# Attention and feed-forward kernel on one core: the scales of the normalising copied into plain rows, and side work of the second sequence and of the repeated sequences put in another order

## The chip, the core and the metric

The kernel runs on one core of a Trainium2 chip. The metric is the device time in microseconds (us) of one execution. Three executions of the kernel before give a median of 845.23 us (844.14 to 845.76). A further execution was profiled. About 0.2% of the time (1.7 us) is what a measurement of this kernel can tell from no change.

The engines are PE (TensorE, matmuls), DVE (VectorE), ACT (ScalarE), POOL (GpSimd) and SP (SyncE), which here only issues the transfers between DRAM and the on-chip memory, in a fixed order.

## The reference

Eight sequences of 512 rows by 512 features. Each is normalised, and the normalised rows go into an attention-like block and a feed-forward block with weights of which only the sign counts; both results and the input are added.

```python
def _layernorm(x, axis=-1, eps=1e-05):
    m = jnp.mean(x, axis=axis, keepdims=True)
    v = jnp.var(x, axis=axis, keepdims=True)
    return (x - m) / jnp.sqrt(v + eps)
...
        Xn = _layernorm(X, gamma, beta)
        QKV = Xn @ W_in + b_in
        Q, K, V = jnp.split(QKV, 3, axis=-1)
        K = _rotary(K, ROT_DIM)
        V = _rotary(V, ROT_DIM)
        A = jnp.sum(_cos_sim(K) * _cos_sim(V), axis=-2)
        A = (1.0 - IDENTITY_WEIGHT) * A + IDENTITY_WEIGHT
        Y = A[:, None, :] * Q
        Y = Y @ W_out + b_out
        return Y + X
...
        up_w = ste_sign(up_weight)
        down_w = ste_sign(down_weight)
        hidden = jnp.einsum('bsd,hd->bsh', x, up_w) * up_scale
        hidden = jax.nn.relu(hidden)
        out = jnp.einsum('bsh,dh->bsd', hidden, down_w) * down_scale
        return out * output_scale
    x = L0_attn_X
    xn = _layernorm(x, axis=-1)
    x = x + _L0_attn_ref(xn, ...) + _L0_ffn_ref(xn, ...)
```

## The kernel before

**Stages.** The eight sequences are worked one after the other. Sequence 0 and sequence 1 ("the second sequence") are written out as `plain_sequence`; sequences 2 to 6 are one loop body (`sequence(b, False)`, five repetitions) and sequence 7 is the same body without the preparation of a next one. Each engine has its own program, and semaphores join them. Every product is split into a high and a low part in the engine's fast format, so one product takes two or three matmuls.

**A plain sequence.** PE makes keys and values and then runs a loop over c = 0 to 17: `up_proj(c)` (8 matmuls of 512 columns, L1709 and L1710) for the 16 blocks of the hidden layer, and two steps behind it `down_proj(c - 2)` (8 matmuls, L1721 and L1722). I call them up(c) and down(c). Between them ACT's `relu(c)` (L833, L834) and DVE's `hidden_lo(c)` (L1249) make the block's high and low parts. The queries and the output projection follow. ACT, DVE and SP run loops over the same c, in which side work is placed by hand: "at c = 9" means behind what the engine does for block c = 9.

**Side work of the second sequence.** It prepares for the quicker scheme of the later ones, in which seven products stand for eight.
- *Sign chunks.* up(c) reads its sign weights from a ring of four slots. `plain_up` (L422) loads chunk c + 4 once up(c) is through.
- *Sums.* POOL's `up_sums(j)` (L677 to L682, four operations) adds and subtracts the chunks 2j and 2j + 1, and SP's `keep_up_sums(j)` (L401, three transfers) writes the result to DRAM. There is one buffer, so `up_sums(j + 1)` waits until the transfers of `keep_up_sums(j)` have landed. SP stands still in `keep_up_sums(j)` until POOL is through.
- *Weight quarters.* `raw_quarter(half, i)` (L417) loads a quarter of the weights, ACT's `scaled_value(half)` (L767) scales one of them in place, DVE's `weight_quarter` (L1186) combines them, and `weights_hi` and `weights_lo` split the result.
- *Next normalising.* `load_rows` loads the rows of the next sequence, DVE takes their statistics, `next_scales` makes mean and scale of each row, SP's `store_scales` (L479) writes them to DRAM and `spread_scales` (L483) reads them back to all partitions, 512 KB into `kvb[:, 0]`. There they lie interleaved, with eight numbers of four bytes for each q. DVE's `normalise_cols(k)` (L1051, L1052) subtracts the mean and multiplies by the scale, for the four chunks k of `xz`, and reads them at a step of 32 bytes.
- *Residual.* `residual(r)` (L1256, L1258) prepares row block r of the output.

**The repeated sequences.** Here a pair of hidden blocks (j = 0 to 7) takes seven `up_product`s (4 matmuls of 256 columns each, L1663 and L1664) and four `down_half`s. Products 1, 6, 7 and 4 run up one region X of PSUM, and ACT's `snapshot` (L855) must copy it out before the next of them starts. Behind the down work of an odd block stand, without a break, the products 1, 2, 5 and 6 of the next pair: sixteen matmuls. Product 5 waits for DVE's `join_12` (L1129) of the pair before, and product 6 for `snapshot(j + 1, 1)`. ACT does for each pair, in order: two snapshots, `even_high`, `hidden_hi` of the even and of the odd block (L878), `snapshot(j + 1, 1)`. DVE does `join_22`, side work (`behind_join`), `join_12`, two `summed_lo` (L1160), `join_11`, side work (`behind_split`). Both functions are called once for each j.

## Time and profile before

| | us |
|---|---|
| median of three runs | 845.23 (844.14 to 845.76) |
| the profiled execution | 843.14 |
| its span, first to last instruction | 841.3 |
| PE busy | 817.8 (97%) |
| DVE busy | 629.6 (75%) |
| ACT busy | 344.5 (41%) |
| POOL busy | 173.8 (21%) |
| the 16 transfer engines, share busy on queue 1 | 51.2% |

The span is what the trace shows; 1.8 us of the execution lie around it. PE's share is near the whole, but the share is a mean: a plain matmul stretch and a stretch with waits stand in it together. A wait of PE names what ended it. A duration in these views is that of one instruction; instructions of one engine overlap by about a tenth of a microsecond, so that two in a row take less than the sum.

### The profile page before, as it was taken

To read this page: it belongs to the slowest core of one execution; us is meant where nothing else is said; L and a number is where in the kernel's file an instruction comes from. 1 tells how busy PE (TensorE), PEld (TensorE's weight loads), DVE (VectorE), ACT (ScalarE), POOL (GpSimd) and SP (SyncE) were. 2 spreads that over 40 slices of the span, in tenths; PEclk is the share of its full clock that TensorE was granted. 3 is DMA by queue.
4 is the path that set the end of the run, shared out by engine and by line. 5 is a ranking of instruction groups with operands and counts; after the bars stand their busy time and mean duration, and the time that the engine had idled before them with its cause. 6 is when DMAs were issued, how large, how long until landed. Compare 5 with 4: busy or idle time off the path is not lost.

```text
span 841.3 us, 13895 instructions
## 1 busy us (share of the span) xinstructions
PE 817.8 (97%) x4206; PEld 691.3 (82%) x4206; DVE 629.6 (75%) x1211; ACT 344.5 (41%) x697; POOL 173.8 (21%) x194
## 2 busy tenths in 40 slices
PE   8999999897999999999999999999999999999998
PEld 6788888775888988889888888888888888888886
DVE  7964858678868877697877978679776788868634
ACT  4665324332415434254333534244451543415432
POOL 3478004433213011220202202031021200212000
PEclk9999999999999999999999999999999999999999
DMA  7397535575126861277523783238823478135621
GB/s 278 102 337 239 187 113 225 176 234 197 61 91 193 253 196 60 94 231 251 161 63 103 238 268 102 101 91 253 263 68 101 142 235 264 34 118 163 187 91 51
DMA packets 81174, 139.14 MB, mean 165 GB/s; under 512 B 9952, under 2 KB 19296, under 8 KB 81120
## 3 DMA queue, kind: packets, MB, share of 16 engines
q1 hardware_dynamic: 81120, 138.55, 51.2%
q8 instruction: 17, 0.28, 0.1%
q14 instruction: 37, 0.30, 0.1%
HBM read 116.47 MB, written 22.05 MB: 165 GB/s over the span
## 4 chain that ended last, share of the span: by engine, by line
PE 74%; DVE 9%; DMA 7%; issue 5%; ACT 2%; POOL 1%; SPq 1%; DVEq 0%; ACTq 0%; POOLq 0%
PE bank L1523 8%; PE bank L1522 8%; PE bank L1521 8%; PE bank L1676 7%; PE bank L1675 7%; PE bank L1663 7%; PE bank L1664 6%; PE bank L1578 5%; PE bank L1579 4%; PE bank L1580 4%; DMA kvb<-row_scales 3%; DMA row_scales<-nxt 2%; PE bank L1721 2%; PE bank L1722 2%; PE bank L1709 2%
## 5 line engine op out<-in xcount | busy, mean ns | idle before, releaser
L1676 PE MATMUL bank<-down_ring,hid_lo 128*128 128x512 f32 x384 | 150.8, 393 | 0.0
L1675 PE MATMUL bank<-down_ring,hid_hi 128*128 128x512 f32 x384 | 150.3, 391 | 0.0
L1663 PE MATMUL bank<-sz_hi,up_ring 128*128 128x256 f32 x384 | 101.9, 291 | 6.4 <-ACT snap L855 3.2
L855 ACT ACTIVATE snap<-bank,uscale_c 128x256 f32<-128x256 f32 x144 | 68.1, 473 | 93.4 <-PE bank L1664 92.9
L820 ACT ACTIVATE junk<-kvb 128x512 bf16<-128x512 f32 x64 | 40.2, 629 | 143.0 <-DVE kvb L1092 113.1
L1664 PE MATMUL bank<-sz_lo,up_ring 128*128 128x256 f32 x384 | 98.7, 282 | 0.0
L1129 DVE SCALAR_TENSOR_TENSOR full<-bank,uscale_c,snap 128x256 f32<-128x256 f32 x144 | 68.6, 480 | 27.1 <-ACT snap L855 18.5
L1663 PEld LDWEIGHTS bank<-sz_hi,up_ring 128*128 128x128 f32 x384 | 72.7, 189 | 17.7 <-ACT snap L855 5.5
L1676 PEld LDWEIGHTS bank<-down_ring,hid_lo 128*128 128x128 f32 x384 | 72.4, 189 | 11.0
L1675 PEld LDWEIGHTS bank<-down_ring,hid_hi 128*128 128x128 f32 x384 | 72.5, 189 | 10.6
L1160 DVE SCALAR_TENSOR_TENSOR hid_lo<-full,hid_hi 128x512 fp32r<-128x512 f32 x96 | 66.9, 719 | 14.4 <-ACT hid_hi L878 14.3
L1664 PEld LDWEIGHTS bank<-sz_lo,up_ring 128*128 128x128 f32 x384 | 73.1, 190 | 1.3
L1663 PE MATMUL bank<-zt_hi,up_ring 128*128 128x256 f32 x288 | 73.4, 283 | 0.1
L1664 PE MATMUL bank<-zt_lo,up_ring 128*128 128x256 f32 x288 | 73.1, 282 | 0.0
L878 ACT ACTIVATE hid_hi<-full 128x512 fp32r<-128x512 f32 x96 | 57.8, 627 | 26.9 <-DVE full L1129 20.6
L652 POOL TENSOR_TENSOR prod<-kvb 128x128 f32<-128x128 f32 x32 | 16.4, 514 | 248.0 <-DVE kvb L1092 191.5
L659 POOL TENSOR_TENSOR turned<-prod,rot 128x512 f32<-128x512 f32 x32 | 43.1, 1347 | 83.9 <-DVE prod L1173 77.0
L1663 PEld LDWEIGHTS bank<-zt_hi,up_ring 128*128 128x128 f32 x288 | 54.2, 188 | 4.8 <-issue 0.8
L1664 PEld LDWEIGHTS bank<-zt_lo,up_ring 128*128 128x128 f32 x288 | 54.6, 189 | 3.3
L865 ACT ACTIVATE full<-bank,uscale_c 128x256 f32<-128x256 f32 x48 | 22.7, 474 | 77.0 <-PE bank L1664 67.1
L847 ACT ACTIVATE full<-bank,acol 128x512 f32<-128x512 f32 x32 | 25.0, 781 | 71.3 <-PE bank L1676 36.0
L690 POOL TENSOR_TENSOR kvb<-xz 128x512 f32<-128x512 f32 x6 | 8.1, 1350 | 218.5 <-DVE xz L1052 210.9
(220 smaller groups left out, 1984.7 us busy)
## 6 DMA issues: line engine op xcount, KB each, us to landing
up_ring<-up_store SPq DMA_DIRECT2D x150, 256.0 KB, 3.0
down_ring<-down_store SPq DMA_DIRECT2D x96, 256.0 KB, 3.0
res<-in_x SPq DMA_DIRECT2D x8, 1024.0 KB, 5.4
out<-res SPq DMA_DIRECT2D x32, 256.0 KB, 2.0
xz<-in_x SPq DMA_DIRECT2D x24, 256.0 KB, 3.7
xz<-in_x_cols SPq DMA_DIRECT2D x6, 1024.0 KB, 5.4
up_ring<-up_store SPq DMA_DIRECT2D x48, 128.0 KB, 2.5
xz<-in_up SPq DMA_DIRECT2D x16, 256.0 KB, 3.8
```

Source lines behind the costliest of these rows:

```text
L659: nc.gpsimd.tensor_tensor(turned[:].rearrange("p (a c) i -> p a c i", a=2), prod[:, 0:4, :].rearrange("p (a c) i -> p a c i", a=2), rot[:, ...
L855: nc.scalar.activation(snap[:, i - 1, :], X, ACT.Copy, scale=uscale_c[:, c:c + 1]).then_inc(snapped, 1)
L878: nc.scalar.activation(hid_hi[:, c % HID_SLOTS, :], full[:, c % 2, :], ACT.Relu).then_inc(relu_set, 1)
L1129: nc.vector.scalar_tensor_tensor(out=rows(full[:, c % 2, :]), in0=region, scalar=uscale_c[:, c:c + 1], in1=snap[:, i - 1, :], op0=ALU.mult ...
L1160: nc.vector.scalar_tensor_tensor(out=hid_lo[:, c % HID_SLOTS, :], in0=full[:, c % 2, :], scalar=0.0, in1=hid_hi[:, c % HID_SLOTS, :].bitca ...
L1521: mm(dst, l_hi, r_hi, start=(k == 0), stop=False)
L1522: mm(dst, l_lo, r_hi, start=False, stop=False)
L1523: return mm(dst, l_hi, r_lo, start=False, stop=(k == K - 1))
L1663: mm(region, sign, hi, start=(p in (1, 5, 2) and k == 0), stop=False, skip_group_check=True)
L1664: last = mm(region, sign, lo, start=False, stop=(k == 1), skip_group_check=True)
L1675: mm(banks[r][:], hid_hi[:, c % HID_SLOTS, s], sign, start=(c == 0), stop=False)
L1676: last = mm(banks[r][:], hid_lo[:, c % HID_SLOTS, s], sign, start=False, stop=(c == H - 1))
```

## The change

Two rows of 2 KB per partition that already exist, `acc_r` and `turned`, take plain copies of mean and scale; ACT makes them (`plain_rows`, two ACTIVATE instructions), and DVE normalises from them, over whole rows without a stride. That holds for the second sequence and the repeated ones; in sequence 0 nothing is changed. In the second sequence SP loads the last weight quarter and the next rows at c = 1 ahead of its wait for the sums, and each odd sign chunk ahead of that wait; weight quarters of the second half, their scaling, the scales' transfers behind them, residual and normalising are placed at later c. In the repeated sequences `residual(0)` goes from j = 2 to j = 5, `residual(1)` and `residual(2)` follow, and the first `normalise_cols` comes one place later.

```diff
+            def plain_rows(b, a):
+
+                act.wait_ge(row_scales_in, b * 16 + 16)
+                strided = kvb[:, 0].rearrange("p a (q e) -> p (a q) e", e=2 * R)[:, :, a * R:(a + 1) * R]
+                nc.scalar.activation((scale_rows, mean_rows)[a].rearrange("p (r q) -> p r q", r=R),
+                                     strided.rearrange("p q r -> p r q"), ACT.Copy).then_inc(plain_set, 1)
...
@@ SP, second sequence
-                        if c % 2 and c < H - 1:
-                            keep_up_sums((c + 1) // 2)
+                        if c == 1:
+                            raw_quarter(0, 3)
+                            load_rows(b)
                         if RING <= c < KEEP:
                             sp.wait_ge(up_mm, b * H + (c + 1))
                             plain_up(c + RING)
+                        if c % 2 and c < H - 1:
+                            keep_up_sums((c + 1) // 2)
...
-                        if c == 2:
-                            raw_quarter(0, 3)
-                            load_rows(b)
-                        if 7 <= c < 9:
-                            raw_quarter(1, 2 * (c - 7))
-                            raw_quarter(1, 2 * (c - 7) + 1)
+                        if 8 <= c < 10:
+                            raw_quarter(1, 2 * (c - 8))
+                            raw_quarter(1, 2 * (c - 8) + 1)
@@ ACT, second sequence
-                        if c == 9:
+                        if c == 10:
                             scaled_value(1)
+                        if c == 11:
+                            plain_rows(b, 1)
+                            plain_rows(b, 0)
@@ ACT, repeated sequences
                     hidden_hi(b, 2 * j)
+                    if j == 6 and not last:
+                        plain_rows(b, 1)
                     hidden_hi(b, 2 * j + 1)
                     if j + 1 < PAIRS:
                         snapshot(b, j + 1, 1)
+                    if j == 6 and not last:
+                        plain_rows(b, 0)
@@ DVE, normalise_cols
+                else:
+                    scale, mean, chunk = scale_rows, mean_rows, xz[:, k, :]
...
+                if not first and k == 0:
+                    dve.wait_ge(plain_set, b * 2)
@@ DVE, second sequence
                         if 6 <= c < 8:
-                            weights_lo(0, 2 * (c - 6))
-                            weights_lo(0, 2 * (c - 6) + 1)
-                        if 10 <= c < 14:
-                            weight_quarter(1, c - 10)
-                        if c == 14:
-                            weights_lo(1, 0)
-                            weights_lo(1, 1)
-                        if c == 15:
-                            weights_lo(1, 2)
+                            weights_lo(0, c - 6)
+                        if c == 8:
+                            weights_lo(0, 2)
+                            weights_lo(0, 3)
+                        if 14 <= c < 16:
+                            weights_lo(1, c - 14)
...
-                    if not first and 10 <= c < 14:
-                        normalise_cols(base, b, c - 10, False)
+                    if not first and 12 <= c < 16:
+                        normalise_cols(base, b, c - 12, False)
...
-                    if not first and 8 <= c < 10:
-                        residual(base, b, 2 * (c - 8))
-                        residual(base, b, 2 * (c - 8) + 1)
+                    if not first and c == 9:
+                        residual(base, b, 0)
+                        residual(base, b, 1)
+                    if not first and 10 <= c < 12:
+                        residual(base, b, c - 8)
+                    if not first and 10 <= c < 14:
+                        weight_quarter(1, c - 10)
@@ DVE, behind_join
                 if j == 2:
                     products(base, b, 3, 1)
-                    residual(base, b, 0)
...
-                    residual(base, b, 1)
-                if j >= 6 and not last:
-                    normalise_cols(base, b, 2 * (j - 6), False)
+                    residual(base, b, 0)
+                if j == 6:
+                    residual(base, b, 2)
+                if j == 7 and not last:
+                    normalise_cols(base, b, 1, False)
@@ DVE, behind_split
                 if j == 5:
-                    residual(base, b, 2)
-                if j >= 6 and not last:
-                    normalise_cols(base, b, 2 * (j - 6) + 1, False)
+                    residual(base, b, 1)
+                if j == 6 and not last:
+                    normalise_cols(base, b, 0, False)
+                if j == 7 and not last:
+                    normalise_cols(base, b, 2, False)
+                    normalise_cols(base, b, 3, False)
```

SP in the second sequence, c = 1 and c = 2, before. `win_hi` and `win_lo` to `up_store` are the three transfers of one `keep_up_sums`; `prod<-in_w_in` is `raw_quarter(0, 3)`, and `in_x` is `load_rows`.

```order
L401 DMA up_store<-win_hi 128x512
L401 DMA up_store<-win_lo 128x256 x2
L406 DMA down_store<-sz_hi 128x512 x2
L417 DMA prod<-in_w_in 128x512
L454 DMA kvb<-in_x 128x512 x2
L454 DMA turned<-in_x 128x512
L454 DMA acc_r<-in_x 128x512
```

The same place in the changed kernel:

```order
L421 DMA prod<-in_w_in 128x512
L458 DMA kvb<-in_x 128x512 x2
L458 DMA turned<-in_x 128x512
L458 DMA acc_r<-in_x 128x512
L405 DMA up_store<-win_hi 128x512
L405 DMA up_store<-win_lo 128x256 x2
L410 DMA down_store<-sz_hi 128x512 x2
```

The quarter and the four row loads now stand ahead of the first wait for sums in the loop, its stores and two `sz_hi` stores.

SP in the second sequence, c = 4 and c = 5, before. `up_ring` is a sign chunk, 8 from `up_store` and 9 from `odd_store`; between them are the stores of the sums of j = 3.

```order
L422 DMA up_ring<-up_store 128x512
L406 DMA down_store<-sz_lo 128x512
L401 DMA up_store<-win_hi 128x512
L401 DMA up_store<-win_lo 128x256 x2
L422 DMA up_ring<-odd_store 128x512
L406 DMA down_store<-sz_lo 128x512
```

The same place in the changed kernel:

```order
L426 DMA up_ring<-up_store 128x512
L410 DMA down_store<-sz_lo 128x512
L426 DMA up_ring<-odd_store 128x512
L405 DMA up_store<-win_hi 128x512
L405 DMA up_store<-win_lo 128x256 x2
L410 DMA down_store<-sz_lo 128x512
```

Chunk 9 stands ahead of the wait for those sums, chunk 8 has kept its place; the chunks 11, 13 and 15 move in the same way at c = 7, 9 and 11.

ACT in the second sequence, before, from `relu(9)` (the first two rows) to `relu(12)`. The row `kvb<-kvb,gamma_c` is `scaled_value(1)`.

```order
L833 ACTIVATE full<-bank,uscale_c 128x512
L834 ACTIVATE hid_hi<-bank,uscale_c 128x512
L767 ACTIVATE kvb<-kvb,gamma_c 128x512
L833 ACTIVATE full<-bank,uscale_c 128x512
L834 ACTIVATE hid_hi<-bank,uscale_c 128x512
L833 ACTIVATE full<-bank,uscale_c 128x512
L834 ACTIVATE hid_hi<-bank,uscale_c 128x512
L833 ACTIVATE full<-bank,uscale_c 128x512
L834 ACTIVATE hid_hi<-bank,uscale_c 128x512
```

The changed kernel, from `relu(10)` to `relu(12)`:

```order
L844 ACTIVATE full<-bank,uscale_c 128x512
L845 ACTIVATE hid_hi<-bank,uscale_c 128x512
L771 ACTIVATE kvb<-kvb,gamma_c 128x512
L844 ACTIVATE full<-bank,uscale_c 128x512
L845 ACTIVATE hid_hi<-bank,uscale_c 128x512
L833 ACTIVATE acc_r<-kvb 128x512
L833 ACTIVATE turned<-kvb 128x512
L844 ACTIVATE full<-bank,uscale_c 128x512
L845 ACTIVATE hid_hi<-bank,uscale_c 128x512
```

The scaling now stands behind `relu(10)`, and the two copies out of `kvb` stand between `relu(11)` and `relu(12)`.

ACT in the loop body at j = 6, before, from `even_high(6)` to `snapshot(7, 1)` (REGISTER_ALU rows work out a count to wait for):

```order
L865 ACTIVATE full<-bank,uscale_c 128x256
L872 REGISTER_ALU
L873 REGISTER_ALU
L878 ACTIVATE hid_hi<-full 128x512
L875 REGISTER_ALU
L877 REGISTER_ALU
L878 ACTIVATE hid_hi<-full 128x512
L854 REGISTER_ALU
L855 ACTIVATE snap<-bank,uscale_c 128x256
```

The same place in the changed kernel, up to the second copy, behind which `snapshot(7, 2)` follows:

```order
L876 ACTIVATE full<-bank,uscale_c 128x256
L883 REGISTER_ALU
L884 REGISTER_ALU
L889 ACTIVATE hid_hi<-full 128x512
L831 REGISTER_ALU
L833 ACTIVATE acc_r<-kvb 128x512
L886 REGISTER_ALU
L888 REGISTER_ALU
L889 ACTIVATE hid_hi<-full 128x512
L865 REGISTER_ALU
L866 ACTIVATE snap<-bank,uscale_c 128x256
L833 ACTIVATE turned<-kvb 128x512
```

One copy stands between the two `hidden_hi`, the other behind `snapshot(7, 1)`.

## Rows read from the trace of the kernel before

**Rows 1.** Waits of PE, whole span: engine, line, waited for; us in total, times, longest.

```profile
PE bank L1721 <- DVE hid_lo L1249: 7.1, 3, 3.5
...
PE bank L1663 <- DVE full L1129: 3.1, 11, 0.4
PE bank L1709 <- DMA up_ring<-odd_store: 2.6, 3, 1.4
```

**Rows 2.** Busy time by stretch: from:to, length, then busy us of each engine.

```profile
159.24:212.38 53.14, 43.49 (x179) 33.61 (x178) 38.87 (x63) 16.34 (x28) 21.00 (x24) 0.97 0.69 227
165.44:167.25 1.81, 1.81 (x9) 1.50 (x8) 1.77 (x5) 0.42 (x1) 1.17 (x2) 1.00 0.68 257
196.00:199.50 3.50, 3.37 (x8) 2.70 (x9) 3.47 (x5) 2.30 (x4) 1.51 (x2) 0.51 0.48 150
371.81:374.75 2.94, 2.39 (x18) 2.01 (x16) 2.76 (x5) 1.13 (x3) 0.26 (x1) 1.00 0.87 253
379.85:381.75 1.90, 1.90 (x18) 1.90 (x16) 1.73 (x4) 1.14 (x3) 0.00 (x0) 1.00 0.67 191
401.79:404.95 3.16, 2.46 (x17) 2.08 (x17) 2.98 (x5) 1.13 (x3) 0.00 (x0) 1.00 0.76 222
```

**Rows 3.** Timeline of SP, second sequence: start us, duration us, line, transfer.

```profile
157.45 0.45 SPq L417 DMA_DIRECT2D prod<-in_w_in  x1
...
171.00 0.45 SPq L422 DMA_DIRECT2D up_ring<-odd_store  x1
...
187.91 0.39 SPq L483 DMA_DIRECT2D kvb<-row_scales  x1
```

**Rows 4.** Timeline of DVE, second sequence.

```profile
162.08 0.75 DVE L1186 SCALAR_TENSOR_TENSOR prod<-prod,gamma_c,part 128x512 f32<-128x512 f32 x1 [6.43 <-DMA prod<-in_w_in]
...
187.03 0.69 DVE L1249 TENSOR_TENSOR hid_lo<-full,hid_hi 128x512 fp32r<-128x512 f32 x1 [4.32 <-ACT hid_hi L834]
...
192.85 1.51 DVE L1051 TENSOR_TENSOR xz<-xz,kvb 128x512 f32<-128x512 f32 x1 [4.46 <-DMA kvb<-row_scales]
```

**Rows 5.** Timeline of POOL, second sequence, `up_sums(2)` and the start of `up_sums(3)`.

```profile
158.07 0.73 POOL L677 TENSOR_TENSOR win_hi<-up_ring 128x256 fp32r<-128x256 f32 x1 [2.97 <-DMA up_store<-win_lo]
...
160.25 0.74 POOL L682 TENSOR_TENSOR win_lo<-up_ring,win_hi 128x256 fp32r<-128x256 f32 x1
166.08 1.02 POOL L677 TENSOR_TENSOR win_hi<-up_ring 128x256 fp32r<-128x256 f32 x1 [5.09 <-DMA up_store<-win_lo]
```

**Rows 6.** Timeline of ACT, second sequence.

```profile
185.13 0.72 ACT L767 ACTIVATE kvb<-kvb,gamma_c 128x512 f32<-128x512 f32 x1 [7.46 <-DMA kvb<-in_w_in]
```

**Rows 7.** Transfers of two kinds: count, KB each, median us from issue to landing.

```profile
kvb<-row_scales SPq DMA_DIRECT2D x7, 512.0 KB, 5.3
...
up_store<-win_lo SPq DMA_DIRECT2D x17, 128.0 KB, 2.1
```

**Rows 8.** Timeline of sequence 3 at j = 2.

```profile
370.59 1.48 POOL L659 TENSOR_TENSOR turned<-prod,rot 128x512 f32<-128x512 f32 x1 [3.60 <-DVE prod L1173]
...
370.95 1.67 DVE L1258 TENSOR_TENSOR res<-res,bout_bc 128x512 f32<-128x512 f32 x1
```

**Rows 9.** Timeline of sequence 3 at j = 6.

```profile
400.41 1.18 DVE L1051 TENSOR_TENSOR xz<-xz,kvb 128x512 f32<-128x512 f32 x1 [1.14 <-DMA kvb<-row_scales]
...
401.29 0.63 ACT L878 ACTIVATE hid_hi<-full 128x512 fp32r<-128x512 f32 x1 [0.17 <-ACT full L865]
```

**Rows 10.** Groups of instructions by line and form: busy us, mean ns of one.

```profile
L855 ACT ACTIVATE snap<-bank,uscale_c 128x256 f32<-128x256 f32 x144 | 68.1, 473 | 93.4 <-PE bank L1664 92.9
...
L1051 DVE TENSOR_TENSOR xz<-xz,kvb 128x512 f32<-128x512 f32 x28 | 33.5, 1196 | 11.8 <-DMA kvb<-row_scales 10.0 <-DMA xz<-in_x_cols 1.8
...
L833 ACT ACTIVATE full<-bank,uscale_c 128x512 f32<-128x512 f32 x32 | 22.0, 687 | 41.3 <-PE bank L1710 28.8 <-DVE hid_lo L1249 12.3
...
L1056 DVE TENSOR_TENSOR zt_lo<-xz,zt_hi 128x512 fp32r<-128x512 f32 x28 | 17.4, 685 | 0.0
...
L808 ACT ACTIVATE zt_hi<-xz 128x512 fp32r<-128x512 f32 x28 | 15.3, 627 | 0.0
```

More of the change, by code:

```diff
@@ L150, in attention_ffn_kernel @@
         x_rows = [kb, vb, turned[:].rearrange("p a i -> p (a i)"), acc_r[:].rearrange("p a i -> p (a i)")]
+        mean_rows, scale_rows = x_rows[3], x_rows[2]
         v_raw = [kb, vb, acc_p[:].rearrange("p a i -> p (a i)"), acc_r[:].rearrange("p a i -> p (a i)")]
@@ L250, in attention_ffn_kernel @@
         row_scales_in = sem("row_scales_in")
+        plain_set = sem("plain_set")
         res_in = sem("res_in")
@@ L1040, in normalise_cols @@
             def normalise_cols(base, b, k, first):
-                scale, mean = (kvb[:, 0].rearrange("p a (q e) -> p (a q) e", e=2 * R)[:, :, a * R:(a + 1) * R]
-                               .rearrange("p q r -> p r q") for a in range(2))
-                chunk = xz[:, k, :].rearrange("p (r q) -> p r q", r=R)
+                if first:
+                    scale, mean = (kvb[:, 0].rearrange("p a (q e) -> p (a q) e", e=2 * R)[:, :, a * R:(a + 1) * R]
+                                   .rearrange("p q r -> p r q") for a in range(2))
+                    chunk = xz[:, k, :].rearrange("p (r q) -> p r q", r=R)
+                else:
+                    scale, mean, chunk = scale_rows, mean_rows, xz[:, k, :]
                 if first:
@@ L1048, in normalise_cols @@
                     dve.wait_ge(x_in, b * 16)
-                if k == (FIRST_COLS[0] if first else 0):
+                if first and k == FIRST_COLS[0]:
                     dve.wait_ge(row_scales_in, b * 16 + 16)
+                if not first and k == 0:
+                    dve.wait_ge(plain_set, b * 2)
                 link(base, nc.vector.tensor_tensor(chunk, chunk, mean, ALU.subtract))
@@ L1358, in plain_sequence @@
                 else:
+                    weights_lo(1, 2)
                     weights_lo(1, 3)
```

## Prediction

> **What bounds the kernel now.** I read the page's table first: PE is busy for 97% of the span, so only time in which PE stands still can be won, unless work leaves PE, and none does. The waits of PE show what it stands still for [rows 1]: DVE's `hidden_lo` in the second sequence (7.1 us in three waits), the odd sign chunks there (2.6 us in three), and in the repeated sequences many small waits for DVE's `join_12`. A wait understates its cost, so I take the cost from lengths of stretches [rows 2]. Eight matmuls of 512 columns without a wait take 1.81 us (165.44 to 167.25). From the first matmul of up(6) at 159.24 to the first query matmul at 212.38 PE has 80 up and 96 down matmuls to do. Those are 22 times 1.81, or 39.9 us, in 53.14: 13.3 us are lost. Part of that is clock: after the 3.5 us wait that ended at 196.1 the granted clock was 0.51, the lower level of 1.2 GHz, until about 199.5, and eight matmuls took some 3.45 us there, 1.6 too many. In the repeated sequences the sixteen matmuls behind the down work take 1.90 us undisturbed (379.85), but 2.94 behind j = 2 and 3.16 behind j = 6. That is 1.04 us, six times (sequences 2 to 7), and 1.26 us, five times (sequences 2 to 6). In all 13.3 + 6.2 + 6.3 = 25.8 us lie in the places that the change touches.
>
> **The three large losses of the second sequence, one by one.** DVE waits until 162.08 for the last quarter of the first half [rows 4], which SP issued only at 157.45 [rows 3], behind its wait for sums. SP then loads chunk 9 at 171.00, again behind such a wait. ACT waits 7.46 us, until 185.13, for the quarter that it scales [rows 6]; `relu(10)` is queued behind it, and `hidden_lo(10)` comes at 187.03. Then DVE waits until 192.85 for the scales [rows 4], issued at 187.91, with `hidden_lo(11)` queued behind the normalising.
>
> **The change, the second sequence.** I lay a timetable over it with PE never waiting: up(c) starts at 159.24 + 3.62 (c - 6), and down(c) 9.06 later than up(c).
> - *Last quarter, first half.* It moves past five issues of 0.45 us [rows 3], and past the wait. From 157.45 that is 155.2 at the latest, and landing took 4.6 us: 159.8. With 0.75 and 0.69 us on DVE [rows 4], `hidden_lo(4)` is done by 161.2 at the latest; down(4) is due at 161.05. This stall goes. The four row loads also leave the time of the third sums.
> - *Sums.* `up_sums(2)` takes from 158.07 to 160.99, 2.9 us [rows 5]; I take 3.2, since one operation in the rows took 1.02 instead of 0.73. Then come three issues (1.3 us) and the landing, 2.1 in the median [rows 7]. The cycle is 6.6 us. Before, the third sums started 5.09 us after the second ones ended, since their stores landed among the row loads [rows 5]. The new ends are: third 167.6, fourth 174.2, fifth 180.8. PE asks for two chunks every 7.25 us, so the cycle just keeps up. The odd chunks are early; for the even ones I leave 0.3 us.
> - *Scales.* Behind the fifth sums SP issues three stores, a down store, two quarters, then the scales: at 183.5. The landing took 4.9 us in this place (187.91 to 192.85; the median of seven is 5.3 [rows 7]): 188.4.
> - *The copies.* No row has ACT reading at a step of 32 bytes. The lower bound is ACT's plain copy of 512 elements, 627 ns [rows 10], or 0.53 of its queue with the overlap. DVE takes 1196 ns for the strided form and 685 for a plain one. 256 columns more cost ACT 214 ns (473 against 687), so 512 elements cost 0.43 us; doubled, the copy takes 1.06, or 0.96 of the queue. The upper bound is everything doubled, 1.25. I take 0.96, nearest to what DVE shows of the same operand.
> - *The new wait.* ACT comes to the copies before the scales and stands there, with `relu(12)` behind it, for which `hidden_lo(12)` and down(12) wait. 188.4 + 1.9 + 1.3 (`relu`) + 0.7 (`hidden_lo`) = 192.3; down(12) is due at 190.05. That is 2.3 us lost, 2.5 with the restart.
> - *The tail.* DVE has four chunks to normalise behind that, at 1.3 us instead of 2.3 [rows 10], two last quarters and two splittings, squeezed into c = 12 to 15. I count 0.8 us of waits at down(14) and down(15).
>
> Lost after: 0.3 + 2.5 + 0.8 = 3.6. Won: 13.3 - 3.6 = **9.7 us**. The scaling of the second quarter now holds up `relu(11)` until about 183.5, but down(11) is due at 186.4, so this is hidden; without that cover each us would cost one.
>
> The Trainium skill, page "SBUF — State Buffer", section "Door 1: The DMA port swizzle", says that steps over more than 16 bytes lose full bandwidth, which would also hold for ScalarE. The trace agrees for VectorE, 1196 against 685 ns. By that rule the copy is dear, as taken; by the plain row alone it would cost half and the sum would be 3 us better.
>
> **The change, j = 2.** The residual add that ran there took 1.67 us, since POOL's `turned` ran from 370.59 for 1.48 [rows 8]; `join_12` came behind it. Without `residual(0)`, 0.58 + 1.67 us, it is ready when product 3 ends, before product 5 asks. The residual goes to j = 5 and the others follow, where POOL does nothing and nothing waits. Won: 1.04 times 6 = **6.2 us**. The lower bound is half, 3.0, if POOL's 1.48 us holds up another DVE operation there.
>
> **The change, j = 6.** `join_12` stood behind the normalising of chunk 0, which waited until 400.41 for the scales [rows 9]. Now `residual(2)` stands there and ends by 400.5. But ACT has a copy more ahead of `snapshot(7, 1)`: from 401.29, two `hidden_hi` (0.58 each), the snapshot 0.47 and the copy give 402.9 + 0.96 = 403.9. Product 6 is due at 401.79 + 12/16 of 1.90 = 403.2. That loses 0.7, with the restart 0.8, where 1.26 was lost. Won: 0.46 times 5 = **2.3 us** (with the copy at 0.53 about 4.4, at 1.25 about 0.9). The second copy stands behind the snapshot, beside down work of 0.9 us, and is hidden.
>
> Normalising from plain rows spares DVE about 4 us for a sequence, but PE does not wait for its end: nothing is won by it directly.
>
> **The sum.** 9.7 + 6.2 + 2.3 = 18.2. From the profiled execution's 843.14 that gives 824.9; the median of the runs shown is 2.1 us above that execution, so I predict **827.0**.
>
> **Rivals.**
> - *Late scales (0.24).* The engines of the transfers are 0.69 busy over this stretch [rows 2], the same bytes now go in ten us less, and the landings grow. With a cycle of 7.5 instead of 6.6 the fifth sums end 2.7 us later, PE waits 5 us at down(12), and the clock falls as at 196 before: 2.7 + 1.6. The second sequence wins 5.4, and the time is 831.3. For it: the stores of the second sums took 3.8 us to land (5.09 less three issues [rows 5]). Against it: the median of 2.1 [rows 7].
> - *Cheap copy (0.10).* If ACT reads the stride at full speed, 0.53, then j = 6 gives 2.1 more and the second sequence 0.9: 824.0.
> - *j = 2 stays (0.09).* If the 1.48 us of POOL's `turned` hold up `join_12` itself, nothing goes there: 833.2. Against it: `join_12` reads PSUM and one row of SBUF, the slowed add reads two. The same page, section "Who interferes with whom", says that a VectorE instruction with two SBUF inputs contends with GpSimd's reads, and by that rule the join is spared.
> - *Slower (0.04).* In the loop ACT reaches the copy at about 401.9, 1.5 us after the scales were there. If the scales landed over 1.5 + 18.2/5 = 5.1 us later than now in each of the five sequences, ACT's queue, and with it the snapshots, would wait for them and all would be lost; at 6.5 us later it is 852. Landing is 5.3 in the median of seven, and the issue stays in its place, so this is unlikely.
> - *No effect (0.03).* The lost time goes back into other waits for the same transfers, within 0.2%.
>
> **The numbers.** The forecast itself has 0.50, with its own range of 824 to 830. The range takes the second sequence's 5.4 to 11, j = 2's 3.0 to 6.2 and j = 6's 0.9 to 4.4: 9.3 to 21.6 us won, or 836 to 823.5; I give 822.5 to 836. Within 0.2% (1.7 us) has 0.03, slower 0.04, faster 0.93.
>
> **What would show it.** The stretch up(6) to the first query should fall from 53.1 to 43.5 us, with one wait of 2 to 3 us at down(12), released by `hidden_lo`, and ACT idle before the copies on the scales. The sixteen matmuls behind j = 2 should take 1.9 us, those behind j = 6 2.7 with a wait for the snapshot, and the copy about 1.06 us. It is wrong if sums come at 7.5 us or more, if the clock falls, or if j = 6 takes 3 us or more.

## The result and the profile after

The changed kernel takes 832.93 us in the median of four runs (831.07 to 837.18), the kernel before 845.5 us beside it (844.14 to 847.04). The ratio, formed from all of these runs and not from the two medians, is 0.9858, with a 95% interval of 0.9816 to 0.990: 12.0 us less (12.6 by the medians), where 18.2 had been forecast and 827.0 named. The stated range (822.5 to 836) holds the time; the forecast's own range (824 to 830), which had a chance of 0.50, does not. The profiled execution took 833.70 us, its span is 831.9.

The waits of PE in the changed kernel; L1738 is up, L1750 is down in the second sequence, L1692 the products of the repeated sequences. They answer to [rows 1].

```profile
PE bank L1692 <- DMA up_ring<-up_store: 3.6, 4, 1.2
PE bank L1738 <- DMA up_ring<-up_store: 2.6, 1, 2.6
PE bank L1692 <- ACT snap L866: 2.1, 4, 0.6
...
PE bank L1750 <- DVE hid_lo L1272: 1.5, 3, 0.7
```

A row of the kernel before belongs beside them, the snapshot's:

```profile
PE bank L1663 <- ACT snap L855: 3.2, 11, 0.3
```

The waits for `hidden_lo` fell from 7.1 to 1.5 us and those for the odd chunks and for `join_12` are gone. Two rows are new: one wait of 2.6 us for an even chunk, and four, 3.6 us in all, for chunk groups (the sign weights of the seven products) of the repeated sequences. The snapshot was waited for before too, eleven times and 3.2 us in all; now it is four times and 2.1 us, with a longest of 0.6 instead of 0.3.

Four stretches of the changed kernel, the first and the last two to be held against [rows 2]: up(6) to the first query, the time around up(14), the sixteen matmuls behind j = 2 of sequence 3, and those behind j = 6. Then the eight matmuls of up(14) alone. The last three numbers of a row are the granted clock, the share of the transfer engines and the GB/s.

```profile
159.26:206.43 47.17, 43.00 (x178) 33.69 (x178) 34.39 (x58) 18.64 (x30) 21.76 (x23) 0.96 0.67 225
190.00:196.00 6.00, 4.57 (x13) 3.50 (x14) 1.94 (x3) 5.31 (x8) 1.89 (x2) 0.72 0.53 200
366.18:368.09 1.91, 1.91 (x18) 1.90 (x17) 1.73 (x4) 1.14 (x3) 0.07 (x1) 1.00 0.69 203
396.46:399.23 2.77, 2.16 (x17) 1.95 (x16) 1.65 (x3) 2.77 (x5) 0.00 (x0) 1.00 0.78 214
```

```profile
191.43:194.77 3.34, 3.34 (x8) 2.43 (x8) 0.74 (x2) 3.34 (x6) 0.66 (x1) 0.56 0.49 182
```

The first stretch is 47.17 us instead of 53.14. With 39.9 us of work in it, 7.3 us are lost instead of 13.3. Behind j = 2 stands 1.91 us (2.94 before), which is the undisturbed length; it is 1.90 to 1.91 in all six sequences. Behind j = 6 stands 2.77 (3.16 before); it is 2.77 in three of the five sequences, 2.58 in sequence 4 and 2.00, behind a wait for a chunk group, in sequence 2. The up(14), which PE began after standing still for 2.62 us, took 3.34 us at a granted clock of 0.56, where 1.81 is the undisturbed time: 1.5 of the 7.3 us are lost to the lower of the two clock levels.

The second sequence, SP's timeline of the changed kernel, to be held against [rows 3]:

```profile
150.52 0.33 SPq L421 DMA_DIRECT2D prod<-in_w_in  x1
...
164.32 0.47 SPq L426 DMA_DIRECT2D up_ring<-odd_store  x1
...
181.68 0.32 SPq L405 DMA_DIRECT2D up_store<-win_hi  x1
...
184.50 0.43 SPq L487 DMA_DIRECT2D kvb<-row_scales  x1
184.97 0.43 SPq L426 DMA_DIRECT2D up_ring<-up_store  x1
```

The last quarter of the first half is issued 6.9 us earlier and chunk 9 6.7 us earlier. The stores of the fifth sums begin at 181.68, 0.9 us behind my timetable, the scales go out at 184.50, 1.0 behind it, and chunk 14 directly after them.

ACT's timeline there, then DVE's and PE's, each to be held against [rows 4] and [rows 6]:

```profile
182.45 0.72 ACT L771 ACTIVATE kvb<-kvb,gamma_c 128x512 f32<-128x512 f32 x1 [5.03 <-DMA kvb<-in_w_in]
...
190.69 1.13 ACT L833 ACTIVATE acc_r<-kvb 128x512 f32<-128x512 f32 x1 [6.36 <-DMA kvb<-row_scales]
191.73 1.12 ACT L833 ACTIVATE turned<-kvb 128x512 f32<-128x512 f32 x1
```

```profile
194.03 0.69 DVE L1272 TENSOR_TENSOR hid_lo<-full,hid_hi 128x512 fp32r<-128x512 f32 x1 [5.80 <-ACT hid_hi L845]
```

```profile
191.43 0.76 PE L1738 MATMUL bank<-zt_hi,up_ring 128*128 128x512 f32 x1 [2.62 <-DMA up_ring<-up_store]
```

The scales land at about 190.7, 6.2 us after their issue. ACT has stood still for 6.36 us by then, with `relu(12)` behind it, and `hidden_lo(12)` comes at 194.03. But this is not what holds PE first: up(14) begins only at 191.43, 2.62 us late, since chunk 14, issued at 184.97, took 6.5 us to land. (The landing of a transfer is read here as the time from its issue to the first instruction that had waited for it.) Two late transfers lie side by side.

The copies and the normalising, by line, in the changed kernel (busy us, mean ns), against [rows 10]:

```profile
L1074 DVE TENSOR_TENSOR xz<-xz,acc_r 128x512 f32<-128x512 f32 x24 | 17.0, 708 | 1.9 <-ACT turned L833 1.9
...
L833 ACT ACTIVATE turned<-kvb 128x512 f32<-128x512 f32 x6 | 7.1, 1184 | 0.0
```

The copy takes 1184 ns (I had taken 1060), the normalising 708 ns instead of 1196.

### The profile page after: what moved, and what is told of

Read it like the earlier page. It is cut to its first block, busy times and chain, and to the rows that moved or that the text cites. A ratio compares the mean times of both kernels' runs of the same rounds, so it can differ in the third digit from the quotient of the medians.

```text
span 831.9 us, 13907 instructions
## 1 busy us (share of the span) xinstructions
PE 814.6 (98%) x4206; PEld 690.3 (83%) x4206; DVE 606.4 (73%) x1211; ACT 356.8 (43%) x709; POOL 175.2 (21%) x194
## 4 chain that ended last, share of the span: by engine, by line
PE 80%; DVE 6%; DMA 5%; issue 3%; POOL 2%; ACT 1%; SPq 1%; DVEq 0%; ACTq 0%; POOLq 0%
PE bank L1705 9%; PE bank L1704 9%; PE bank L1692 9%; PE bank L1693 8%; PE bank L1550 8%; PE bank L1552 8%; PE bank L1551 8%; PE bank L1607 4%; PE bank L1608 4%; PE bank L1609 4%; DMA up_ring<-up_store 3%; PE bank L1738 2%; PE bank L1750 2%; PE bank L1739 2%; PE bank L1751 2%
## 5 line engine op out<-in xcount | busy, mean ns | idle before, releaser
L1692 PE MATMUL bank<-sz_hi,up_ring 128*128 128x256 f32 x384 | 100.2, 287 | 4.7 <-DMA up_ring<-up_store 2.4
L1152 DVE SCALAR_TENSOR_TENSOR full<-bank,uscale_c,snap 128x256 f32<-128x256 f32 x144 | 68.8, 481 | 39.1 <-ACT snap L866 24.0
L1692 PEld LDWEIGHTS bank<-sz_hi,up_ring 128*128 128x128 f32 x384 | 72.8, 190 | 13.4 <-ACT snap L866 3.9
L1704 PEld LDWEIGHTS bank<-down_ring,hid_hi 128*128 128x128 f32 x384 | 72.5, 189 | 10.6
L1692 PE MATMUL bank<-zt_hi,up_ring 128*128 128x256 f32 x288 | 73.4, 283 | 1.2 <-DMA up_ring<-up_store 1.2
L1692 PEld LDWEIGHTS bank<-zt_hi,up_ring 128*128 128x128 f32 x288 | 54.2, 188 | 5.9 <-issue 2.1
L858 ACT ACTIVATE full<-bank,acol 128x512 f32<-128x512 f32 x32 | 25.0, 781 | 74.5 <-PE bank L1705 39.9
```

What stands on the lines that cost most here:

```text
L1152: nc.vector.scalar_tensor_tensor(out=rows(full[:, c % 2, :]), in0=region, scalar=uscale_c[:, c:c + 1], in1=snap[:, i - 1, :], op0=ALU.mult ...
L1692: mm(region, sign, hi, start=(p in (1, 5, 2) and k == 0), stop=False, skip_group_check=True)
L1704: mm(banks[r][:], hid_hi[:, c % HID_SLOTS, s], sign, start=(c == 0), stop=False)
```

## The experiments

All ratios are to runs of the kernel before that were taken on the same chip beside the kernel in question. The interval is 95%.

**1. The changed kernel once more, and its three parts alone.**

> The changed kernel once more, unchanged, to see what of its profile repeats. In its first profile PE waited for sign chunks of the repeated sequences at j = 5 and 6, 5.4 us in all over sequences 2 to 6, which the kernel before did not show. Theory A (landing times vary from execution to execution, and the changed kernel has less slack in front of them): this profile shows the waits again, but of another size and in other sequences, somewhere between 0 and 6 us, and the span moves by as much. Theory B (the waits belong to the new order of instructions): the same waits of 1 us or more in sequences 3 and 5, within 0.5 us. In both the second sequence loses 7.3 us again (one wait for chunk 14 of about 2.6 us, lower clock behind it). Ratio to the kernel before 0.984 to 0.988.

Measured: 832.37 us, ratio 0.9858 (0.9835 to 0.9881). PE's waits in its profile:

```profile
PE bank L1692 <- ACT snap L866: 2.3, 5, 0.6
PE bank L1738 <- DMA up_ring<-up_store: 2.2, 1, 2.2
...
PE bank L1692 <- DMA up_ring<-up_store: 1.1, 1, 1.1
```

The chunk of the second sequence (L1738) waits again. For the chunk groups of the repeated sequences (L1692) there is one wait of 1.1 us, in sequence 6, where there had been four and 3.6 us. Up(6) to the first query takes 46.7 us (159.17 to 205.91), so that 6.9 us are lost there. Theory A holds: the size of the waits for chunk groups changes from execution to execution. The spans of the changed kernel's runs (829.3 to 835.4 us) vary by as much as these waits do; that the waits make all of that spread isn't shown.

The second kernel is the kernel before with `residual(0)` alone moved. It stands in `behind_split` at j = 5 here; in the changed kernel it stands in `behind_join` of that j, and the other two residuals move behind it.

```diff
                     products(base, b, 3, 1)
-                    residual(base, b, 0)
...
                 if j == 5:
+                    residual(base, b, 0)
                     residual(base, b, 2)
```

> The kernel before, with residual(0) of the repeated sequences taken from j = 2 to the side work behind the splitting at j = 5, and nothing else. Theory: the 1.04 us behind j = 2 vanishes in six sequences, 6.2 us, and nothing takes its place: about 839.1, ratio 0.9926. Rival (POOL's operation of 1.48 us holds up another DVE operation, or the gain is given back in later waits for transfers): 0 to 3 us, ratio 0.9965 to 1.0.

Measured: 839.28 us, ratio 0.9942 (0.9923 to 0.9961), 4.9 us. The stretch behind j = 2 in sequence 3 of this kernel:

```profile
371.79:373.69 1.90, 1.90 (x17) 1.90 (x16) 1.73 (x4) 1.14 (x3) 0.06 (x1) 1.00 0.77 215
```

It has its undisturbed length, 1.90 to 1.91 us in all six sequences, so the mechanism is as told and the 1.04 us are won each time. This profile had three waits for chunk groups at j = 5, 3.4 us in all, which stand against it. They cost less than that, since in the same three sequences the waits at j = 6 are gone, as in sequence 3 (3.16 us in the kernel before [rows 2]):

```profile
402.40:404.31 1.91, 1.91 (x18) 1.91 (x17) 1.82 (x4) 1.14 (x3) 0.00 (x0) 1.00 0.77 220
```

That DVE and ACT catch up while PE waits for a chunk group is the likely reason; it isn't shown. These waits come without ACT's copies too, so that the copies aren't what makes them. The interval holds the 6.2 expected.

The third kernel has the changed kernel's second sequence and the repeated sequences of before (`normalise_cols` there from the strided scales, the residual at j = 2).

> The changed kernel's second sequence with the repeated sequences of the kernel before (they normalise from the strided scales, and keep the residual at j = 2). Theory: the second sequence wins 6.0 us, as the stretch from up(6) to the first query shows in the first profile (47.2 against 53.1 us): about 839.3, ratio 0.993. Rival (the gain is given back by a later start of the first repeated sequence, whose sums come later): 3 us or less, ratio above 0.996.

Measured: 838.90 us, ratio 0.9938 (0.9919 to 0.9957), 5.2 us, near the 6.0 of the profile. The rival (0.996 or more) lies just outside the interval.

The fourth is the kernel before, with `plain_rows` and the plain normalising in the repeated sequences only.

> The kernel before, with only the repeated sequences' normalising changed: two copies by ACT at j = 6, and the chunks normalised from plain rows one place later; the residual stays at j = 2. Theory: behind j = 6 the sixteen matmuls take 2.77 us instead of 3.1, and the 0.2 us at j = 7 goes: 0.5 us in five sequences, 2.5 us, ratio 0.997. Rival (the ACT copies are what makes the transfers' waits appear, or they cost as much as they save): 0 or a loss, ratio 1.0 or more.

Measured: 843.10 us, ratio 0.9994 (0.9978 to 1.0009): nothing that can be told from no change. PE's waits in the repeated sequences of this kernel:

```profile
PE bank L1684 <- ACT snap L865: 4.3, 11, 0.6
...
PE bank L1684 <- DVE full L1147: 1.4, 6, 0.3
```

The wait for the snapshot (4.3 us) is larger than the 3.2 of the kernel before and the wait for `join_12` smaller (1.4 against 3.1 [rows 1]): most of what DVE gives back ACT's copy takes. The sixteen matmuls behind j = 6 of sequence 3 in this kernel:

```profile
402.89:405.51 2.62, 2.27 (x17) 2.07 (x17) 1.65 (x3) 2.62 (x4) 0.00 (x0) 1.00 0.80 239
```

They take 2.62 to 2.83 us in its five sequences and 2.85 to 3.19 in the kernel before, 1.6 us less in all. The interval (from 1.9 us won to 0.8 lost) holds that too; the 2.5 expected is outside it. The three parts give 4.9 + 5.2 + 0.5 = 10.6 us, and the whole 12.0 in both measurements. The intervals of the parts are some 1.5 us wide to each side, so that they add up within them; as the second kernel shows, they aren't wholly independent either.

**2. Where the second sequence loses its 7.3 us.** Chunk 14 ahead of the quarters and scales:

```diff
-                        if RING <= c < KEEP:
+                        if RING <= c < KEEP and c != 10:
...
                             keep_up_sums((c + 1) // 2)
+                        if c == 9:
+                            sp.wait_ge(up_mm, b * H + 11)
+                            plain_up(14)
```

> The changed kernel, with sign chunk 14 of the second sequence loaded at c = 9 directly behind the stores of the fifth sums, ahead of two weight quarters and of the scales. Theory A (two transfers come late side by side; the chunk's wait only covers the wait for the scales through ACT's queue): the wait for chunk 14 of 2.6 us goes, down(12) waits 3.5 to 4 us for hidden_lo instead, and the time stays within 1 us, ratio 0.985 to 0.987. Theory B (the late chunk is the cause and the scales are hidden): 2.6 us and the lower clock behind it are won, 4 us, ratio 0.981.

Measured: 831.55 us, ratio 0.9853 (0.9829 to 0.9877). PE in this kernel, first matmul of down(12):

```profile
195.49 0.79 PE L1753 MATMUL bank<-down_ring,hid_hi 128*128 128x512 f32 x1 [4.86 <-DVE hid_lo L1275]
```

The wait for the chunk is gone and one of 4.86 us for `hidden_lo(12)` stands in its place. The stretch from up(6) to the first query is 47.2 us, as in the changed kernel. Theory A holds: taking one of the two late transfers away uncovers the other.

The scales too ahead of the down store and the quarters:

```diff
                             plain_up(14)
+                            spread_scales(b)
...
-                        if c == 9:
-                            spread_scales(b)
```

> As the run before, with the scales' broadcast too ahead of the down store and the two weight quarters. 0.75 MB less stands in the queues ahead of it, at 300 GB/s 2.5 us. Theory (the landing time of the scales, 6.2 us against the 4.9 that I took, comes from what is queued ahead): they land 2 to 3 us earlier than at 190.7, PE loses about 3 us less in the second sequence, ratio 0.981 to 0.983. Rival (the landing is as slow whatever stands ahead, or the late quarters then hold up DVE's combining): under 1 us.

Measured: 829.84 us, ratio 0.9828 (0.9805 to 0.9852). ACT and then PE in this kernel:

```profile
188.84 1.17 ACT L835 ACTIVATE acc_r<-kvb 128x512 f32<-128x512 f32 x1 [4.21 <-DMA kvb<-row_scales]
```

```profile
193.02 0.50 PE L1752 MATMUL bank<-down_ring,hid_hi 128*128 128x512 f32 x1 [2.03 <-DVE hid_lo L1274]
```

The scales, issued at 183.88, land 5.0 us later and 1.9 us earlier than in the changed kernel (2 to 3 expected), and PE's wait at down(12) is 2.03 us. Up(6) to the first query:

```profile
159.12:204.66 45.54, 42.59 (x178) 33.97 (x178) 32.38 (x57) 18.51 (x30) 21.34 (x24) 0.96 0.66 219
```

That is 1.6 us less than in the changed kernel, where about 3 were expected. The landing itself repeats over the profiles: with the down store and the two quarters queued ahead of the scales it is 5.5 to 6.5 us in all eight profiles with that order, with them behind it is 5.0 to 5.1 in all three (this one, the kernel with both edits and the one with all edits), near the 4.9 of the kernel before. So the longer landing came from what was queued ahead.

ACT's copies behind `relu(13)`:

```diff
-                        if c == 11:
+                        if c == 13:
                             plain_rows(b, 1)
                             plain_rows(b, 0)
...
-                    if not first and 12 <= c < 16:
-                        normalise_cols(base, b, c - 12, False)
+                    if not first and 13 <= c < 16:
+                        normalise_cols(base, b, c - 13, False)
+                    if not first and c == 15:
+                        normalise_cols(base, b, 3, False)
```

> The changed kernel, with ACT's two copies of the second sequence behind relu(13) instead of relu(11), and the normalising of the four chunks at c = 13, 14, 15 and 15. Theory: relu(12) and relu(13) no longer stand behind the wait for the scales, so that down(12) and down(13) wait for nothing; the wait for chunk 14 of 2.6 us stays, with the lower clock behind it, and of the 7.3 us lost 4.5 remain: 2 to 3 us better, ratio 0.982 to 0.984. Rival (the waits at down(13) to down(15) only move to the end of the sequence, since DVE's normalising and POOL's sums of rows end later): no gain, 0.986 or more.

Measured: 830.96 us, ratio 0.9851 (0.9824 to 0.9878). PE in this kernel, up(14):

```profile
192.86 0.47 PE L1740 MATMUL bank<-zt_hi,up_ring 128*128 128x512 f32 x1 [2.22 <-DMA up_ring<-up_store]
```

The chunk is still waited for, and no wait for `hidden_lo` of 0.3 us or more is left ahead of the queries. Up(6) to the first query:

```profile
160.72:205.49 44.77, 42.21 (x179) 34.11 (x179) 33.52 (x56) 18.70 (x30) 21.50 (x24) 0.96 0.68 223
```

That is 2.4 us less than in the changed kernel, as expected, but the ratio does not show it: by time alone this run is inconclusive. Both edits together, the chunk and the scales ahead and the copies behind `relu(13)`:

> The changed kernel, with both edits of the second sequence together: chunk 14 and the scales ahead of the down store and the two quarters, and the copies behind relu(13), normalising from c = 13. Theory (the 7.3 us lost are two waits side by side, one for the late chunk and one through ACT's queue, and each edit alone uncovers the other): 1 to 1.5 us remain, 6 us better than the changed kernel, ratio 0.978 to 0.980. Rival (the two edits give no more than the better of them alone): ratio 0.9825 to 0.985.

Measured: 826.89 us, ratio 0.9791 (0.977 to 0.9813), the fastest kernel of this study: by the ratios 17.7 us under the kernel before and 5.7 us under the changed one. PE's waits for DVE in it (L1754 is down, L1554 the query and output products):

```profile
PE bank L1754 <- DVE hid_lo L1274: 1.5, 2, 0.9
...
PE bank L1554 <- DVE hid_lo L1301: 1.3, 2, 0.8
```

Up(6) to the first query:

```profile
159.38:201.74 42.36, 40.83 (x179) 32.89 (x179) 32.24 (x56) 18.35 (x30) 21.15 (x23) 1.00 0.66 220
```

It takes 42.4 us, 2.5 us over the work, where it was 7.3, and the granted clock no longer falls (1.00). A part shows up behind it: 1.3 us of waits for `query_lo`, where there were 0.3. DVE's normalising ends 1.2 us behind PE's first query matmul here and 0.1 ahead of it in the changed kernel; that this makes those waits is likely and not shown. The theory holds; 1 to 1.5 us were expected to remain and 2.5 do. In this stretch the two edits give 1.6 and 2.4 us alone and 4.8 together, so that most of the gain adds and only a part of it needs both. (The changed kernel's own two profiles differ by 0.4 us here.)

**3. The repeated sequences.** The copies behind the snapshots:

```diff
                     hidden_hi(b, 2 * j)
-                    if j == 6 and not last:
-                        plain_rows(b, 1)
                     hidden_hi(b, 2 * j + 1)
                     if j + 1 < PAIRS:
                         snapshot(b, j + 1, 1)
                     if j == 6 and not last:
-                        plain_rows(b, 0)
+                        plain_rows(b, 1)
...
                     snapshot(b, j, 2)
+                    if j == 7 and not last:
+                        plain_rows(b, 0)
```

> The changed kernel, with ACT's two copies of the repeated sequences moved: the mean behind hidden_hi(13) and snapshot(7, 1), the scale behind snapshot(7, 2). Theory (the first copy, 1.04 us of ACT's queue, delays the snapshot for which PE waits): the sixteen matmuls behind j = 6 go from 2.77 to 1.9 us, 0.87 us in five sequences, 4.3 us, ratio to the kernel before 0.981 instead of 0.986. Rival (the chunks' normalising on DVE, which waits for both copies, comes later and holds up join_22(7), or the time goes into a wait for transfers): under 2 us better.

Measured: 834.14 us, ratio 0.9887 (0.986 to 0.9914). The expected gain did not come: by the ratios it is 2.4 us slower than the changed kernel, with intervals that overlap. DVE in sequence 3 of this kernel, then PE's waits:

```profile
400.39 0.69 DVE L1074 TENSOR_TENSOR xz<-xz,acc_r 128x512 f32<-128x512 f32 x1 [1.88 <-ACT turned L833]
```

```profile
PE bank L1692 <- DVE full L1152: 3.7, 5, 0.7
...
PE bank L1692 <- DMA up_ring<-up_store: 1.6, 2, 1.3
```

No snapshot is waited for any more, but DVE stands 1.88 us before the first chunk's normalising, for the second copy, and `join_22(7)` (L1152) is queued behind: PE waits about 0.74 us for it in each of the five sequences. The rival was right. So in the next run that chunk is normalised behind `join_22(7)`:

```diff
                 if j == 7 and not last:
-                    normalise_cols(base, b, 1, False)
+                    normalise_cols(base, b, 0, False)
...
-                if j == 6 and not last:
-                    normalise_cols(base, b, 0, False)
                 if j == 7 and not last:
+                    normalise_cols(base, b, 1, False)
                     normalise_cols(base, b, 2, False)
```

> As the run with the copies behind the snapshots, but the first chunk is normalised behind join_22(7) instead of ahead of it, the other three behind the last splitting. Theory (in that run the snapshot's wait was gone, and only DVE's wait of 1.9 us for the second copy, ahead of join_22(7), made PE wait 0.74 us a sequence): no wait of PE at j = 6 or 7 is left, 0.87 us in five sequences against the changed kernel, 4.3 us, ratio 0.981. Rival (DVE's normalising now ends too late for the splitting and POOL's sums of the next sequence): PE waits at the start of the next sequence and the gain is under 2 us.

Measured: 829.70 us, ratio 0.9813 (0.9793 to 0.9834). PE's waits of this kernel for transfers (L1737 is up, L1691 the products of the repeated sequences):

```profile
PE bank L1737 <- DMA up_ring<-up_store: 4.0, 2, 3.1
PE bank L1691 <- DMA up_ring<-up_store: 2.5, 3, 1.4
```

For the repeated sequences no wait for ACT or DVE is among its longest seven; what is left there is transfers. Measured against 0.9858 that is 3.8 us, near the 4.3 expected; its interval lies just below the one of the changed kernel's repetition (0.9835 to 0.9881) and overlaps that of the first measurement.

The columns of the next sequence loaded behind the scales:

```diff
                     if j == 5 and not last:
                         spread_scales(b)
+                        sp.wait_ge(roots_due, b + 3)
+                        load_cols(b)
...
                     if j == 4 and not last:
-                        sp.wait_ge(roots_due, b + 3)
-                        load_cols(b)
                         store_scales(b)
```

> The changed kernel, with the load of the next sequence's columns (1 MB) in the repeated sequences behind the broadcast of the scales instead of ahead of the store of the scales. Theory (the 1 MB fills the queues ahead of the chunk groups and of the store, which makes PE's waits for chunks at j = 5 and 6 and the 4.0 to 5.4 us until the store has landed): the store lands in under 3.5 us, PE does not wait for a chunk at j = 5 or 6, 1 to 5 us better than the changed kernel, ratio 0.980 to 0.985. Rival (the load then collides with the chunks behind it, or normalising waits for the columns): waits of the same size at j = 6 and 7, ratio 0.986 or more.

Measured: 848.89 us, ratio 1.005 (1.0033 to 1.0067), slower than the kernel before. SP in sequence 3 of the changed kernel (store of the scales, then their broadcast), and the same in this one:

```profile
384.36 0.34 SPq L483 DMA_DIRECT2D row_scales<-nxt  x1
...
389.77 0.34 SPq L487 DMA_DIRECT2D kvb<-row_scales  x1
```

```profile
388.79 0.34 SPq L483 DMA_DIRECT2D row_scales<-nxt  x1
...
392.31 0.34 SPq L487 DMA_DIRECT2D kvb<-row_scales  x1
```

The store's landing in the median of all sequences, in the changed kernel and then in this one:

```profile
row_scales<-nxt SPq DMA_DIRECT2D x7, 4.0 KB, 4.7
row_scales<-nxt SPq DMA_DIRECT2D x7, 4.0 KB, 1.4
```

The half that concerns the store was right: with the 1 MB behind it the store lands in 1.4 us instead of 4.7, and the broadcast goes out 3.5 us after it instead of 5.4. The other half was wrong. PE's waits of this kernel, and its stretches around j = 6 of sequence 3 (PE busy, then granted clock, share of the transfer engines, GB/s at the end):

```profile
PE bank L1692 <- DMA up_ring<-up_store: 14.3, 5, 3.8
```

```profile
396.00:400.00 4.00, 3.73 (x21) 2.89 (x19) 2.38 (x5) 1.87 (x4) 0.00 (x0) 1.00 0.99 343
400.00:404.00 4.00, 1.97 (x13) 1.98 (x14) 1.61 (x3) 2.44 (x4) 0.00 (x0) 0.91 0.96 354
404.00:408.00 4.00, 4.00 (x18) 3.45 (x17) 1.70 (x3) 1.27 (x3) 0.00 (x0) 0.67 0.53 137
```

The 0.5 MB of scales and the 1 MB of columns now follow each other, the engines are 0.96 to 0.99 busy, and the chunk groups of j = 6, queued behind, come 2.0 to 3.8 us late. The clock falls behind that wait, as at 196 us in [rows 2]. The load had been in the better place.

> The three runs before in one kernel. If the losses are separate, their gains add: 4.3 + 6 + 2 us against the changed kernel, ratio 0.971 to 0.974. If they share a cause (transfer time given back elsewhere), it is no better than 0.977.

Measured: 845.81 us, ratio 1.0015 (0.9993 to 1.0037). Neither ratio expected came. The kernel holds the edit that costs 16 us, and is only 3.0 us better by the ratios than the run with that edit alone. It can't tell whether the other two add without that edit; that combination wasn't run.

## Why the prediction was right or wrong

The time lies in the stated range, but 12.0 us were won and not 18.2: the gains came where they were forecast, but two terms of the sum were too large. The second sequence's was 3.7 us too large by the profile and 4.5 by the run of that part alone, j = 6's 1.8 us by its run. The stretch up(6) to the first query, forecast at 43.5 us, took 47.2, and its one wait of over 2 us stands at up(14), for a transfer, and not at down(12). One of the three signs of being wrong that the prediction names did come: the clock fell. The two others didn't: up to the fifth sums no cycle reached 7.5 us, and j = 6 stayed under 3 us.

- **Last quarter, odd chunks, order on SP: right.** Both stalls are gone; the sums ended at about 167.8, 175.1 and 181.6 where 167.6, 174.2 and 180.8 stood in the timetable. The second cycle was 7.3 us rather than 6.6, since three of POOL's operations took 1.19 to 1.25 us, where one of 1.02 had been allowed for. The rival of a cycle of 7.5 us all through did not come.
- **Landing of the scales and of chunk 14: this is the step that failed.** The prediction gave the scales the 4.9 us that they had taken before, and left 0.3 us for all even chunks. They took 6.2 and 6.5 us. I had counted the issues ahead of them but not the bytes: in 180 to 190 us two quarters, a down store, the sums' stores and the scales stand in the same queues. Experiment 2 shows it for the scales: with the down store and the quarters behind them they land in 5.0 to 5.1 us instead of 5.5 to 6.5. For chunk 14 the wait is gone as soon as it is issued ahead of them. The term "won in the second sequence" was 9.7 and measured 6.0 in the profile, 5.2 in the run of that part alone. The clock at its lower level behind the wait for the chunk is part of it: 1.5 us at up(14), a term that the sum had at nothing.
- **The wait that moves to ACT: right in kind.** `relu(12)` stood behind the copies as told; `hidden_lo(12)` was done at 194.7 instead of 192.3. PE showed no wait for it, since up(14) ended only then.
- **The tail: too small.** 0.8 us of waits had been counted at down(14) and down(15); it was 1.5 us, at down(13), down(14) and down(15).
- **j = 2: right in mechanism and size.** 1.90 to 1.91 us in six sequences; 4.9 us in the run alone, with an interval of 3.3 to 6.5.
- **j = 6: right in length, 2.77 against about 2.7.** The copy took 1.18 us, near the bound with everything doubled (1.25). The term of 2.3 us was too large as time won: alone it is 0.5 us, with an interval from a loss of 0.8 to a gain of 1.9. The 1.26 us lost before were those of sequence 3; over the five sequences of that profile it was 5.8 us, not 6.3.
- **Not in the sum at all:** waits for chunk groups at j = 5 and 6 of the repeated sequences, 3.6 and 1.1 us in two profiles of the same kernel. An example from the first is this wait of PE in sequence 3:

```profile
390.29 0.38 PE L1692 MATMUL bank<-sz_hi,up_ring 128*128 128x256 f32 x1 [1.06 <-DMA up_ring<-up_store]
```

The group was issued at 384.83, at the same place relative to PE's work as before; its landing took over 5 us. PE waited for 1.06 us there. The profile of the kernel before shows no such wait. Why these landings differ between two executions stays open.
- **Late scales as a rival** was the nearer account. Its premise, that landings grow since the same bytes go in less time, is what happened, its 5.4 us for the second sequence stand beside 6.0 and 5.2 measured, and the clock fell as it says; its 831.3 is nearer than 827.0. It placed the growth in the stores of the sums and the wait at down(12). Those stores kept their time up to the fifth sums, and it was the scales and chunk 14 that came late.

## What to carry to other kernels

A landing time read from a profile belongs to the bytes that stood ahead of that transfer in its own place: if an edit pushes transfers together, count the bytes ahead of each one that is waited for, not only the issues. Where two late arrivals lie side by side, the time may not show the removal of one: loading chunk 14 earlier alone changed nothing (0.9853), moving the copies alone took 2.4 us out of the stretch but showed nothing in the ratio (0.9851), and both, with the scales earlier too, gave 5.7 us (0.9791). Work that moves to an idle engine still has a place in that engine's queue: ask who stands behind it, and put it behind the last operation that the bounding engine waits for.

## What the runs showed of the hardware

ScalarE's copy from a source at a step of 32 bytes took 1184 ns for 512 elements, and the plain one 627 [rows 10]: nearly twice in all. The prediction had doubled only the part per element (0.43 us by its estimate); either that part grew to 2.3 times, or the rest of the instruction grew too, and one size can't tell which. VectorE had shown 1196 against 685. The Trainium skill's rule on steps over 16 bytes (page "SBUF — State Buffer", section "Door 1: The DMA port swizzle") agrees with these numbers for ScalarE too, and with 1196 against 708 for VectorE; the only step that was run here is 32 bytes, so that no run shows where the loss begins.
